# Gathering the permuted token rows of a Mamba layer inside its last chunk instead of after it

## The edit

In the last chunk SyncE loads the 64 rows of `ssm_out`, two rows at a time, into three staging tiles (`tap`, `bcT` and `w_dt`, which are free by then), and GpSimd adds each pair of rows to `fin_r` between its scalings. The residual is loaded group by group instead of at once, the first two groups one body earlier. The last six rows of `ssm_out` (steps 58 to 63) are zeroed in DRAM at the start and never stored; VectorE writes them to `late_rows`, which lies in `w_in`, behind a row of zeros. At the end VectorE adds to each of the 64 rows of `fin_r` the late row that `late_order` names, or the row of zeros, and the groups are stored. To give GpSimd time for the additions, its ten pair additions are left out of the last chunk (TensorE sums each scaled state itself) and nine more scalings go to ScalarE. Semaphores and index tables follow.

```diff
 FIN = 8
+LATE = 3 * HALF
+STAGE = 2
+STAGES_IN = STEPS // STAGE
+FIN_ORDER = (1, 0, 2, 3, 4, 5, 6, 7)
+ON_SCALAR_LAST = tuple(sorted(ON_SCALAR + (12, 20, 24, 28, 30, 32, 38, 40, 44)))
...
-        tap = sb("tap", [P, TOK], ssm_mem)
-        bcT = sb("bcT", [P, TOK], ssm_mem)
+        tap_bcT = sb("tap_bcT", [P, 2, TOK], ssm_mem)
+        tap, bcT = tap_bcT[:, 0, :], tap_bcT[:, 1, :]
...
-        yo = sb("yo", [P, 2, 2, D], ssm_mem)
+        yo = sb("yo", [P, T, D], ssm_mem)
...
-        fin_y = sb("fin_y", [P, STEPS, D], end_mem)
...
+        def on_scalar_of(c):
+
+            return ON_SCALAR_LAST if c == CHUNKS - 1 else ON_SCALAR
+
+        def scalings(on_scalar, c, i):
+
+            return sum((k in on_scalar_of(c)) == on_scalar for k in range(i))
+
+        def paired_of(c):
+
+            return () if c == CHUNKS - 1 else PAIRED
...
+        def stored_before(k, q):
+
+            return 16 + 16 * min(k, CHUNKS - 1 - q)
+
+        def yo_rows(k, q):
+
+            late_first = 1 + (k - (CHUNKS - 1)) * T + HALF * q + LATE - T
+            if late_first > 0:
+                return late_rows[:, late_first:late_first + HALF, :]
+            return yo[:, HALF * q:HALF * q + HALF, :]
+
+        late_rows = w_in[:, :, :].rearrange("p a (r f) -> p (a r) f", f=D)
+        stage = [side.rearrange("p (r f) -> p r f", f=D) for side in (tap, bcT, w_dt[:, :])]
+        EARLY_SLOTS = tuple(5 + n * 54 // STAGES_IN for n in range(STAGES_IN))
+
+        def loaded_order(table, first, count, engine, most):
+
+            return nc.values_load_multi_w_load_instructions(
+                table[0:1, first:first + count], engines=[engine], min_val=0, max_val=most,
+                skip_runtime_bounds_check_because="VectorE has clamped the table to this range")[1]
...
+            sp.wait_ge(s_zeroed, 2)
+            apart(sp)
+            for a, b in ((STEPS - LATE, STEPS - T), (STEPS - T, STEPS)):
+                sp.dma_start(ssm_out[:, a:b, :], yo[:, 0:b - a, :]).then_inc(s_late0, 16)
+
             def store_rows(c, q):
 
                 sp.wait_ge(s_yo, c * 2 + q + 1)
                 apart(sp)
-                sp.dma_start(ssm_out[:, bass.ds(c * T + 2 * q, 2), :], yo[:, q, :, :]).then_inc(s_y_out[q], 16)
-
-            def prefetch_resid():
-
-                sp.wait_ge(s_state, (CHUNKS - 1) * ITEMS)
-                summed_item(sp, CHUNKS - 2, ITEMS - 1)
-                moved(sp, CHUNKS - 1, "x3")
-                for g in range(STEPS // FIN):
-                    sp.dma_start(fin_r[:, g * FIN:(g + 1) * FIN, :], resid_seq[:, g * FIN:(g + 1) * FIN, :])\
-                        .then_inc(s_fin_r, 16)
+                sp.dma_start(ssm_out[:, bass.ds(c * T + 2 * q, 2), :], yo_rows(c, q)).then_inc(s_y_out[q], 16)
+
+            def load_resid(g):
+
+                if g == FIN_ORDER[0]:
+                    taps_added(sp, CHUNKS - 1)
+                    sp.wait_ge(s_carried, CHUNKS)
+                elif g == FIN_ORDER[1]:
+                    filled(sp, CHUNKS - 1, "z3")
+                elif g == FIN_ORDER[2]:
+                    sp.wait_ge(s_state, (CHUNKS - 1) * ITEMS)
+                    summed_item(sp, CHUNKS - 2, ITEMS - 1)
+                    moved(sp, CHUNKS - 1, "x3")
+                elif g == FIN_ORDER[6]:
+                    filled(sp, CHUNKS - 2, "out1")
+                apart(sp)
+                sp.dma_start(fin_r[:, g * FIN:(g + 1) * FIN, :], resid_seq[:, g * FIN:(g + 1) * FIN, :])\
+                    .then_inc(s_fin_r[g], 16)
+
+            def stage_rows():
+
+                sp.wait_ge(s_late0, 32)
+                for q in range(2):
+                    sp.wait_ge(s_y_out[q], stored_before(CHUNKS, q))
+                for n in range(STAGES_IN):
+                    g, part = FIN_ORDER[n * STAGE // FIN], n * STAGE % FIN
+                    if part == 0:
+                        rows_f = loaded_order(order, g * FIN, FIN, mybir.EngineType.SP, STEPS - 1)
+                    reached(sp, s_early, n - 2)
+                    apart(sp)
+                    for r in range(STAGE):
+                        sp.dma_start(stage[n % 3][:, r:r + 1, :], ssm_out[:, bass.ds(rows_f[part + r], 1), :])\
+                            .then_inc(s_staged[n % 3], 16)
+                    if part == FIN - STAGE and (n + 1) * STAGE // FIN + 1 < STEPS // FIN:
+                        load_resid(FIN_ORDER[(n + 1) * STAGE // FIN + 1])
 
             for c in BODIES:
...
-                if scanned(c - 1):
+                if scanned(c - 1) and c - 1 < CHUNKS - 2:
                     store_rows(c - 1, 1)
+                if c == CHUNKS - 2:
+                    load_resid(FIN_ORDER[0])
+                    load_resid(FIN_ORDER[1])
                 if c == CHUNKS - 1:
-                    prefetch_resid()
+                    stage_rows()
                 if c + 3 < CHUNKS:
                     filled(sp, c + 2, "h1")
                     apart(sp)
                     gather(c + 3)
-                if scanned(c):
+                if scanned(c) and c < CHUNKS - 1:
...
-            for q in range(2):
-                eng.wait_ge(s_y_out[q], 16 * CHUNKS + 16)
-            for g in range(first, STEPS // FIN, 2):
-                for t in range(g * FIN, (g + 1) * FIN):
-                    row = eng.value_load(order[0:1, t:t + 1], min_val=0, max_val=STEPS - 1)
-                    eng.dma_start(fin_y[:, t:t + 1, :], ssm_out[:, bass.ds(row, 1), :]).then_inc(s_fin_y[g], 16)
...
+            gp.memset(yo[:, :, :], 0.0).then_inc(s_zeroed, 1)
+
+            def add_early(n):
+
+                g, part = FIN_ORDER[n * STAGE // FIN], n * STAGE % FIN
+                gp.wait_ge(s_fin_r[g], 16)
+                gp.wait_ge(s_staged[n % 3], 16 * STAGE * (n // 3 + 1))
+                if n == 0:
+                    filled(gp, CHUNKS - 1, "z3")
+                    gp.memset(late_rows[:, 0:1, :], 0.0).then_inc(s_late_zero, 1)
+                acc = fin_r[:, g * FIN + part:g * FIN + part + STAGE, :]
+                gp.tensor_tensor(acc, acc, stage[n % 3], ALU.add).then_inc(s_early, 1)
...
-                if scanned(c) and i not in ON_SCALAR:
+                if scanned(c) and i not in on_scalar_of(c):
                     scale_state(c, i)
-                if scanned(c) and i - 1 in PAIRED:
+                if scanned(c) and i - 1 in paired_of(c):
                     add_pair(c, i - 1)
+                for n in range(STAGES_IN):
+                    if c == CHUNKS - 1 and i == EARLY_SLOTS[n]:
+                        add_early(n)
...
+                if k == 0:
+                    ve.wait_ge(s_late0, 32)
+                if k == CHUNKS - 1 or (k, q) == (CHUNKS - 2, 1):
+                    filled(ve, CHUNKS - 1, "z3")
+                ve.wait_ge(s_y_out[q], stored_before(k, q))
+                ve.tensor_tensor(yo_rows(k, q), side_of(k, job)[:, :].rearrange("p (a b) -> p a b", b=D),
...
-            ve.wait_ge(s_fin_r, 16 * (STEPS // FIN))
+            ve.wait_ge(s_early, STAGES_IN)
+            ve.wait_ge(s_late_zero, 1)
+            ve.wait_ge(s_yo, 2 * CHUNKS)
             for g in range(STEPS // FIN):
-                rows_g = slice(g * FIN, (g + 1) * FIN)
-                ve.wait_ge(s_fin_y[g], 16 * FIN)
-                ve.tensor_tensor(fin_r[:, rows_g, :], fin_r[:, rows_g, :], fin_y[:, rows_g, :], ALU.add)\
-                    .then_inc(s_sum, 1)
+                late = loaded_order(late_order, g * FIN, FIN, mybir.EngineType.DVE, LATE)
+                for r in range(FIN):
+                    row = fin_r[:, g * FIN + r:g * FIN + r + 1, :]
+                    ins = ve.tensor_tensor(row, row, late_rows[:, bass.ds(late[r], 1), :], ALU.add)
+                ins.then_inc(s_sum, 1)
...
+            ve.tensor_scalar(order_f[:, 1, :], order_f[:, 0, :], float(STEPS - 1), float(LATE + 1 - STEPS), ALU.min, ALU.add)\
+                .then_inc(s_late_order, 1)
+            ve.wait_ge(s_late_order, 1)
+            ve.tensor_scalar(late_order[:, :], order_f[:, 1, :], 0.0, float(LATE), ALU.max, ALU.min)\
+                .then_inc(s_late_order, 1)
```

More of the change, by code:

```diff
@@ L80, in build @@
         order = sb("order", [1, STEPS], dt=I32)
+        late_order = sb("late_order", [1, STEPS], dt=I32)
         w_in = sb("w_in", [P, FB, 2 * DI])
@@ L254, in build @@
         s_prep_a = sem("mamba_constants_scalar")
-        s_fin_r = sem("final_resid_loaded")
-        s_fin_y = [sem(f"final_y_loaded{i}") for i in range(STEPS // FIN)]
+        s_fin_r = [sem(f"final_resid_loaded{i}") for i in range(STEPS // FIN)]
+        s_staged = [sem(f"early_rows_staged{i}") for i in range(3)]
+        s_early = sem("early_rows_added_gpsimd")
+        s_late0 = sem("late_rows_zeroed_in_dram")
+        s_late_zero = sem("late_zero_row")
+        s_late_order = sem("late_order_steps")
         s_sum = sem("final_sum")
@@ L387, in state_of @@
             return fresh[:, n % GROUP, :] if t % HALF == 0 else state[:, n, :]
-        def scalings(on_scalar, i):
```

(28 more changed lines are left out.)

## The program it belongs to

```python
x = _L0(x, cond, mask, ...)          # attention layer with FiLM, (128, 64, 256)
# _L1, with perm = inv_perm = itok (64 indices drawn from 0 to 255; a gather clamps them to 63)
mod = silu(c) @ W_ada + b_ada
shift, scale, gate = split(mod, 3, axis=1)
h = layernorm(x, gamma, beta) * (1 + scale[:, None, :]) + shift[:, None, :]
h = h[:, perm]
y = mamba(h, ...)                    # sequential over the 64 steps; state (128, 512, 16)
y = y[:, inv_perm]
return x + gate[:, None, :] * y
```

## Where the time went without the edit

| | before |
|---|---|
| measured time, median | 2062.78 us |
| the profiled execution's own time | 2062.29 us |
| its span | 2060.6 us |
| busy over the span: PE, DVE, ACT, POOL | 91%, 92%, 80%, 81% |
| last six of 40 slices, DVE | 9 9 9 9 7 3 |
| last six of 40 slices, POOL | 8 6 6 6 2 0 |
| last six of 40 slices, DMA | 0 0 0 4 0 8 |

### One profiled run, no edit

How to read it: one execution, slowest core, us unless ns; L and a number is a source line. 1 busy time by engine, 2 the same in 40 slices (tenths; PEclk the granted TensorE clock), 3 DMA queues, 4 the chain that set the end, 5 groups by cost and what they waited for, 6 DMA issues and landing times. The chain is left out here.

```text
span 2060.6 us, 42775 instructions
## 1 busy us (share of the span) xinstructions
PE 1881.5 (91%) x12601; PEld 1462.8 (71%) x12601; DVE 1893.7 (92%) x3692; ACT 1642.4 (80%) x3554; POOL 1678.1 (81%) x1914
## 2 busy tenths in 40 slices
PE   4999999996799999999999999999999999998760
PEld 2666666664378778787877878787787878777650
DVE  2999999995699999999999999999999999999973
ACT  1556556563799999999999999999999999999740
POOL 1688888887289999999999999999999999986620
PEclk9999999997899999999999999999999999999995
DMA  5122222221000000000000000000000000000408
GB/s 160 45 68 67 69 65 71 65 64 51 21 1 17 17 12 11 12 17 9 14 17 12 12 12 17 11 17 12 12 12 11 17 14 15 1 12 2 174 31 306
DMA packets 71545, 80.77 MB, mean 39 GB/s; under 512 B 12244, under 2 KB 63636, under 8 KB 69269
## 3 DMA queue, kind: packets, MB, share of 16 engines
q1 hardware_dynamic: 66132, 69.65, 10.5%
q10 hardware_dynamic: 5184, 8.39, 1.2%
HBM read 44.46 MB, written 33.55 MB: 38 GB/s over the span
## 5 line engine op out<-in xcount | busy, mean ns | idle before, releaser
L720 ACT ACTIVATE decay<-dtT,decay_rate 128x256 f32<-128x256 f32 x2048 | 864.0, 496 | 0.5
L596 PE MATMUL bank<-ident,decay 128*128 128x128 f32 x4096 | 614.0, 274 | 48.5 <-DVE state L857 20.7
L596 PEld LDWEIGHTS bank<-ident,decay 128*128 128x128 f32 x4096 | 478.7, 142 | 107.6 <-ACT decay L720 62.4
L611 PEld LDWEIGHTS bank<-ident,scaled 128*128 128x128 f32 x3456 | 409.7, 141 | 181.3 <-issue 145.3
L611 PE MATMUL bank<-ident,scaled 128*128 128x128 f32 x3456 | 523.1, 274 | 2.2 <-POOL scaled L507 0.4
L857 DVE SCALAR_TENSOR_TENSOR fresh<-dtx,bc,bank 128x512 f32<-128x512 f32 x512 | 357.0, 738 | 0.0
L857 DVE SCALAR_TENSOR_TENSOR state<-dtx,bc,bank 128x512 f32<-128x512 f32 x512 | 357.0, 737 | 0.0
L847 DVE TENSOR_TENSOR bank<-bank,state 128x512 f32<-128x512 f32 x512 | 337.1, 690 | 19.6 <-PE bank L596 15.0
L847 DVE TENSOR_TENSOR bank<-bank,fresh 128x512 f32<-128x512 f32 x512 | 335.5, 689 | 14.1 <-PE bank L596 9.3
L507 POOL TENSOR_SCALAR scaled<-state,bc 128x512 f32<-128x512 f32 x384 | 266.2, 701 | 83.1 <-DVE state L857 57.8
L507 POOL TENSOR_SCALAR scaled<-fresh,bc 128x512 f32<-128x512 f32 x384 | 267.6, 700 | 49.8 <-DVE fresh L857 37.4
(11 more groups left out here) (157 smaller groups left out, 3227.7 us busy)
## 6 DMA issues: line engine op xcount, KB each, us to landing
xt<-in_x_dram SPq DMA_DIRECT2D x64, 128.0 KB, 2.3
resid<-x SPq DMA_DIRECT2D x64, 128.0 KB, 1.7
normed<-xh SPq DMA_DIRECT2D x64, 128.0 KB, 1.7
ssm_out<-yo SPq DMA_DIRECT2D x32, 256.0 KB, 2.0
fin_r<-resid SPq DMA_DIRECT2D x8, 1024.0 KB, 11.9
xg<-normed SPq DMA_DIRECT2D x60, 128.0 KB, 2.1
mask_bc<-in_mask_BxS_ik_dram SPq DMA_DIRECT2D x64, 64.0 KB, 3.0
fin_y<-ssm_out SPq DMA_DIRECT2D x32, 128.0 KB, 3.0
```

Source lines behind the costliest of these rows:

```text
L596: mm = pe.transpose(dec_bank[i % DECAY_BANKS][:, m * P:(m + 1) * P], decay[:, i // BLOCK % 2, n % GROUP, m, t % HALF * P:(t % HALF + 1) * ...
L611: mm = pe.matmul(y_bank[t % HALF][:, m * P:(m + 1) * P], scaled[:, i % RING, m * P:(m + 1) * P], ident[:, :], is_transpose=True, start=Fal ...
L720: act.activation(decay[:, block % 2, e // CB, m, :], dtT[c % 2][:, m, half * HTOK:(half + 1) * HTOK], ACT.Exp, scale=decay_rate[:, m, n:n ...
```

## Timing with the edit

New time over old: 0.9849, so faster.

The kernel after the change takes 2033.8 us (median of 4 runs, 2033.03 to 2034.8), against 2064.92 us for the kernel before, timed again beside it. The ratio is 0.9849, with a 95% interval of 0.9829 to 0.9869: 31 us faster. The profiled execution took 2033.47 us and its span is 2031.7 us.

The account below looks back on a forecast made before the run. VectorE sets the pace up to the last gated rows, then the tail's 64 additions do: 2000.5 + 1 + 32 + 4.5 = 2038 us of span, 2 us more measured; predicted 2039 us, range 2028 to 2051.

Parts of the forecast that it names:

- The gathers leave the path: After the last computed row: 60 us follow; the change removes the gathers, leaving 64 one-row additions and 8 MB of stores.
- The last chunk: Last chunk: GpSimd at 67 of 86 us, ScalarE 69, SyncE's row loads 64 to 70; growth of 0 to 3.
- the 64 last additions, 32 us: Tail on VectorE: each one-row addition about 0.5 us with index load and address work, 4 us a group, 32 us.
- the case that the register work were hidden: Tail: with VectorE's register work hidden, the stores would bound it and the span would end near 2027 us.
- My sum of the span: Whole span: 2000.5 + 1 + 32 + 4.5 = 2038 us, and 2 us more as measured time.
- The forecast of the other side: Last chunk: staging rounds run serially, 32 taking 175 us where the chunk has 86, holding back VectorE; near 2128 us; slower 0.03.

## Looking back

### Why the prediction was right

**The outcome and the main cause.** The prediction was faster, 2039 us, between 2028 and 2051; 2033.8 us was measured, 1.5% less than before. The gain comes from the 64 row gathers that followed the last computed row. With them alone left out, the kernel before took 2026.03 us instead of 2062.26, and the time from the last gated rows to the end fell from 60.1 to 24.3 us. The change reaches 27.1 us there, and pays for it nowhere: from the first to the last state operation the last chunk took 86.00 us before and 86.05 after.

**The gathers leave the path.** I had said that nothing computes after the last gated rows, that the gathers and the stores behind them make 60 us, and that inside the last chunk the gathers would lie in the shadow of VectorE. That held, but for VectorE's eight group sums, 18 us of the 60, which lie between the gathers. What also had to be excluded is that only the order was bad, the output stores standing behind all gathers: with each store moved up between the gathers the kernel took 2064.49 us, ratio 0.9999. Gathers and stores mixed kept the DMA engines 96% busy at 344 GB/s and the tail became only 2 us shorter. In the kernel before the engines were busy 74% of the time during the gathers and 97% during the stores, 48 us of work in 58, so most of the tail could go only by moving the gathers out of it.

**The last chunk.** I put GpSimd at 67 of 86 us, ScalarE at 69 and growth of the chunk at 0 to 3 us. GpSimd was busy 66.8 us in the chunk of the kernel after, ScalarE 65.6, and the chunk grew by 0.05 us. The gain of ScalarE was right (6.3 us where I had 6.5); my 62.5 us to start from was too high by 3, as the stretch I had read began 6.3 us before the chunk, where it was 59.3. SyncE issued its 64 row loads in 70 us (1916.6 to 1986.1), at the upper end of my 64 to 70, and the adding engine waited 3.6 us for them. The room made on GpSimd was needed: with the old division of work put back, the chunk took 95.1 us and the kernel 2043.11 us. GpSimd then had 84.8 us of work and was busy without a gap from 1929 to 2003, after it had stood idle for 9 of the chunk's first 16 us, before most additions of rows could start. TensorE waited 16 us for its pair additions, and VectorE 8 us for TensorE.

**The step that missed: the 64 last additions, 32 us.** I had reckoned 0.5 us for each row, 0.33 us of addition and the rest for reading its index into a register and for the address. They took 21.56 us, 0.337 us a row, the additions alone. With the index work removed they took 21.56 us again, and only 1.0 us ahead of the first was saved. One load instruction fetches the eight indices of a group: in the trace of the kernel after it lasts 0.84 us for the first group and 0.60 for the next two (later ones are recorded at up to 1.75 us, and the additions run on through them), and each address takes one register instruction of 57 ns. One load and eight such instructions, 0.13 us apart, come to 1.6 us, less than the 2.7 us of the group's additions, and VectorE's sequencer does them ahead, while the engine still adds. The load for the second group begins at 2006.79 us, when the engine is in the third of the first group's eight additions. I had taken the pace of a load and a transfer for each row on SyncE, 1.09 us, as the measure, and there every row had a load of its own, of which each took 0.27 us. The Trainium skill, in "DMA: Bandwidth & Descriptors", under "Latency and other measured facts", puts the floor of such a register load at about 600 ns. The 0.60 us for eight values on VectorE are near it, but it is no floor here: eight values took 0.52 to 0.55 us on SyncE, and one value 0.26 to 0.28 us on SyncE in the kernel before. For the case that the register work were hidden I had named a span near 2027. That case came true: without the 4.4 us of the late start the span would be 2027.3. But I had the stores bound the tail there, and the additions set its pace, 2.7 us for a group where a store of 1 MB takes 2.5 at 425 GB/s.

**Two errors that partly cancelled.** My sum of the span was 2001.5 for the start of the additions, 32 for them and 4.5 for the last store. Measured were 2005.9, 21.6 and 4.3. The additions came out 10.4 us shorter than forecast, and the start 4.4 us later, which hides part of that. With the quick start the kernel would have taken some 2029 us (an estimate, 2033.8 less 4.4), just inside the lower bound of 2028; that it fell closer to the 2039 is luck. The late start isn't a cost of the change that the runs show: TensorE was granted a clock of 0.64 instead of 0.86 between 38 and 62 us, and the same slow start shows in the kernel before with only its stores moved up, whose front was not touched (first scan operation at 566.73 us), the quick one in the kernel after with only the index work of its last additions removed, whose front was changed (561.93).

**The forecast of the other side** was that staging would run serially and hold back the chunk, to 2128 us. Nothing of that occurred: the longest part of the chain it needed, the wait of GpSimd for a landed row, was 3.6 us in 32 rounds.

**What each part is worth.** Keeping the six late rows on chip saves a store of 3.28 us and a load of 4.24 us in series: with them sent through DRAM the tail became 7.6 us longer and the kernel took 2040.09 us, 6.3 more. The rearranged work of the last chunk is worth 9 us (a chunk of 95.1 us instead of 86.0, and 2043.11 us for the kernel, without it). Residual loads group by group were not tried by themselves.

### What to carry to other kernels

A gather that follows the last computation can often start before it: take early what is already known, treat what isn't known yet as zero, and add the few late rows from on-chip memory at the end. Ask first if the tail is bound by order or by volume; here gathers and stores together kept the DMA engines busy for 48 of 58 us, and reordering gave 2 us of tail. An engine that takes over such work needs room for all of it, counted from the moment at which the work can begin: with 84.8 us of work GpSimd would have fitted into a chunk of 86, but 9 us at its start went unused, and the chunk became 9 us longer.

### What the runs showed of the hardware

Executions begin in more than one way. In the seven profiles TensorE's granted clock between 38 and 62 us is either 0.86 (three of them, the scan begins at 561.7 to 562.2 us) or 0.64 to 0.69 (four of them, 566.3 to 566.7 and, with 0.69, 568.8). In both it was busy 14 to 15 of the 38 us ahead of that stretch and 17 to 18 of its 24 us. In the timed runs of the kernel before, the groups of 2061.3 to 2062.3 and 2066.2 to 2068.5 us agree with this. A difference of 4 us between two kernels of this length can be this alone, so one should compare the first operation of an untouched stage before one reads a median.

VectorE's sequencer runs several instructions ahead of the engine: the load for the second group of additions began while the third of the first eight ran, and register loads of 0.60 us and address instructions of 57 ns cost nothing behind additions of 0.337 us each.

Gathers of rows with 1 KB for each partition moved 223 GB/s with the DMA engines 0.74 busy, stores with 8 KB for each partition 425 GB/s at 1.01.

GpSimd's additions of two operands kept 1.28 us beside a full VectorE and 172 GB/s of DMA traffic, and VectorE stayed at 85.54 busy us in the same stretch. The state operations were recorded at 0.77 us in the last chunk of the kernel after and at 0.735 in the kernel before, but the chunk took the same time, and in three other kernels that gather early they were recorded at 0.74: that difference is one of the record, not of the pace.
